# First three tiles half by half of W1, constants loaded first, weight units from tile 3 on

**Profiler page.** One profiled execution on the slowest core, in us unless ns is written; L12 is line 12 of the kernel. 1 busy time (PEld: TensorE's weight loads), 2 busy tenths in 40 slices (PEclk: granted clock), 3 DMA queues, 4 the chain that ended last, 5 costly groups with the idle time before them and its releaser, 6 DMA issues.

```text
span 1525.6 us, 29748 instructions; the slowest of 8 cores (1511.2 to 1525.6 us)
## 1 busy us (share of the span) xinstructions
PE 1376.4 (90%) x9385; PEld 828.2 (54%) x9447; DVE 1130.2 (74%) x2038; ACT 873.0 (57%) x1256; POOL 420.3 (28%) x502
## 2 busy tenths in 40 slices
PE   0559999999989986799999999999999999999998
PEld 0234444444444444566666666666666666666653
DVE  5445656777677537888888888888888888888883
ACT  1576664678777536655555555555555555555540
POOL 2111111121212000333334324324323333333335
PEclk9889999999999999999999999999999999999999
DMA  9999885577667231113322222232232232232132
GB/s 287 275 253 279 283 268 180 188 230 230 210 219 229 105 72 56 15 43 61 83 54 57 72 69 57 70 71 57 70 71 57 61 81 57 50 91 57 44 82 83
DMA packets 123513, 186.08 MB, mean 122 GB/s; under 512 B 76368, under 2 KB 76384, under 8 KB 123360
## 3 DMA queue, kind: packets, MB, share of 16 engines
q1 hardware_dynamic: 97776, 95.09, 20.2%
q10 hardware_dynamic: 20608, 71.31, 15.8%
q0 software_dynamic: 4976, 17.79, 6.8%
HBM read 141.05 MB, written 43.11 MB: 121 GB/s over the span
## 4 chain that ended last, share of the span: by engine, by line
PE 50%; DVE 23%; issue 10%; DMA 8%; ACT 5%; POOL 2%; DVEq 1%; ACTq 1%; SPq 0%; POOLq 0%
PE bk L490 19%; PE bk L507 9%; PE bk L509 6%; DMA stg<-fw1t 5%; DVE tapA L928 5%; DVE mx L947 4%; PE bT L509 3%; PE bk L433 3%; PE bk L434 3%; PE bk L474 2%; DVE ro L995 2%; PE bk L473 2%; ACT tapA L651 2%; DVE y L932 2%; DMA xr<-xin 1%
## 5 line engine op out<-in xcount | busy, mean ns | idle before, releaser
L490 PE MATMUL bk<-nTw,q 128*128 128x258 bf16 x4096 | 510.0, 274 | 27.6 <-DVE y L932 24.4
L490 PEld LDWEIGHTS bk<-nTw,q 128*128 128x128 fp8e4 x4096 | 394.6, 98 | 146.1 <-issue 42.0
L651 ACT ACTIVATE tapA<-bk,cb_c,cw_c 128x256 f32<-128x256 f32 x512 | 282.6, 559 | 319.5 <-PE bk L490 298.2
L507 PE MATMUL bk<-q,n2T 128*128 128x512 fp8e4 x1024 | 387.4, 378 | 2.7 <-DVE n2T L981 2.6
L928 DVE SCALAR_TENSOR_TENSOR tapA<-bk,cw_c,tapA 128x256 f32<-128x256 f32 x512 | 245.5, 479 | 81.5 <-ACT tapA L651 77.9
L932 DVE SCALAR_TENSOR_TENSOR y<-bk,cw_c,tapA 128x256 f32<-128x256 f32 x512 | 247.7, 484 | 63.9 <-DVE tapA L928 24.0
L390 POOL TENSOR_TENSOR qt<-h2a,s2b 128x1024 f32<-128x1024 f32 x64 | 151.0, 2364 | 403.8 <-DVE n2T L981 217.3
L390 POOL TENSOR_TENSOR qt<-h2b,s2b 128x1024 f32<-128x1024 f32 x64 | 152.4, 2392 | 271.2 <-DVE n2T L981 184.4
L434 PE MATMUL bk<-W1s,xnT 128*128 128x512 bf16 x526 | 202.9, 386 | 2.6 <-issue 2.4
L433 PE MATMUL bk<-W1s,xnT 128*128 128x512 bf16 x508 | 196.9, 388 | 0.1
L509 PE MATMUL bT<-q,n2T 128*128 128x512 fp8e4 x512 | 193.9, 379 | 0.0
(11 more groups left out here) (109 smaller groups left out, 1482.2 us busy)
## 6 DMA issues: line engine op xcount, KB each, us to landing
stg<-fw1t ACTq DMA_DIRECT2D x64, 512.0 KB, 6.9
stg<-fw2t ACTq DMA_DIRECT2D x64, 512.0 KB, 5.5
xr<-xin SPq DMA_DIRECT2D x33, 512.0 KB, 7.8
scr_r<-rt SPq DMA_DIRECT2D x32, 512.0 KB, 6.0
ro<-scr_r SPq DMA_DIRECT2D x32, 512.0 KB, 3.4
ro<-xin POOLq DMA_DIRECT2D x32, 512.0 KB, 5.7
out<-ro SPq DMA_DIRECT2D x32, 512.0 KB, 3.3
scr_n<-nT SPq DMA_DIRECT2D x33, 256.0 KB, 5.1
```

The lines of the kernel that those rows point to most:

```text
L490: i = e.matmul(bank[:, 0:258], q1[:, kc * HID + hc * 128:kc * HID + (hc + 1) * 128], nTw[:, o:o + 258], start=(kc == 0), stop=(kc == KC - 1))
L507: e.matmul(b0[:, 0:512], lhs, q2[:, hc * D:hc * D + 512], start=(hc == 0), stop=(hc == HC - 1))
L651: e.activation(tapA[:, (k % 3) * WIN:(k % 3 + 1) * WIN], bank[:, 1:1 + WIN], Act.Identity, bias=cbc[:, hc:hc + 1], scale=cwc[:, hc * 3 + 1 ...
```

**Timings so far.**

| | before |
|---|---|
| median of 3 runs | 1520.98 us (1519.6 to 1584.16) |
| profiled execution, its own time | 1527.42 us |
| its span (slowest of 8 cores) | 1525.6 us (1511.2 to 1525.6) |
| PE / DVE / ACT / POOL busy | 1376.4 / 1130.2 / 873.0 / 420.3 us |
| DMA | 186.08 MB |
| mean granted clock by core | 0.977 to 0.983 |

**Computes.**

```python
xn = _layernorm(x)                                  # x: (4, 8192, 1024)
# attention branch
h = einsum('btd,de->bte', xn, W1) + b1              # W1: 1024 x 2048
a, g = split(h, 2, axis=-1)
c = depthwise_conv(a * sigmoid(g), softmax(conv_shared_weight))   # 15 taps, 16 heads
A = einsum('btd,de->bte', c, W2) + b2               # W2: 1024 x 1024
# ffn branch: act_quant = per-row int8 rounding,
# weight_quant(w): s = 1/mean|w|, clip(round(w*s), -1, 1)/s
f = bit_linear(xn, w1)                              # w1: 4096 x 1024
f = silu(depthwise_conv1d(f, conv_w, conv_b))       # 3 taps
F = bit_linear(f, w2)                               # w2: 1024 x 4096
return x + A + F
```

**Modification.** The first three tiles are run in the order half 0 of tiles 0, 1, 2, then half 1 of tiles 0, 1, 2, each tile with two PSUM banks of its own, and one more transposed buffer for tile 2. Identity, bias and filter are loaded first on ACT's queue. The bias comes in as 128x16, is split in three bf16 parts, and goes through HBM (scr_b) into rows of brow; from it K = 32 matmuls on row groups replace the 128-row matmuls with the selecting matrix, and bsel is gone. The band matrix is assembled in SBUF and stored once, zeros included. mu units start in tile 3 (1, 3, then 5 per tile) over a ring of 8 buffers instead of 4, and 15 units (1 to 15) stay in SBUF for the second pass; the sum is in tile 18, qu runs 4 per tile from tile 19, and the last 8 units are done in the FFN steps k = 4 to 11. pe_f1 waits for the first 32 units only. In the conv, matmuls for the two heads of a pair alternate.

```diff
+def bg_units(p):
+    if 3 <= p < SUM_AT - 1:                 # SUM_AT = 18
+        i = sum(mu_step(t) for t in range(3, p))
+        return [("mu", u) for u in range(i, min(NU, i + mu_step(p)))]
+    if QU_FROM <= p < NT:                   # QU_FROM = 19, QU_STEP = 4
+        i = QU_STEP * (p - QU_FROM)
+        return [("qu", u) for u in range(i, i + QU_STEP)]
+    return []
+def mu_step(p):
+    return {3: 1, 4: 3}.get(p, 5)
+LEFT = list(range(QU_STEP * (NT - QU_FROM), NU))
...
 def sp(e):
         sp_x(e, 0)
-        for kc in range(0, KC, 2):
-            w1_load(e, 0, kc)
+        w1_load(e, 0, 0)
         sp_x(e, 1)
-        for kc in range(0, KC, 2):
+        w1_load(e, 0, 2)
+        w1_load(e, 0, 4)
+        sp_x(e, 2)
+        w1_load(e, 0, 6)
+        for kc in range(KC):
             w1_load(e, 1, kc)
...
 def pool(e):
         pool_rstd(e, 0)
+        e.wait_ge(v_bp, 1)
+        e.dma_start(out=scr_b..., in_=b1p...).then_inc(d_bs, 16)
         pool_rstd(e, 1)
+        e.wait_ge(d_bs, 16)
+        e.wait_ge(p_set, 2)
+        for i in range(3):
+            e.dma_start(out=brow[i:128:32, :], in_=scr_b[i].rearrange("(q c) -> q c", q=4)).then_inc(d_br, 16)
...
+    def w1_banks(p, s):
+        return (bk[2 * p], bk[2 * p + 1]) if p < 3 else (bk[2 * s], bk[2 * s + 1])
+    def pe_bias(e, p):
+        e.wait_ge(v_gl[1], p)
+        for b, q in ((0, 2), (1, 0), (2, 3), (3, 1)):
+            i = e.matmul(bk[b][:, 0:512], onesb[32 * q:32 * q + 32, :], brow[32 * q:32 * q + 32, :],
+                         start=(b >= 2), stop=(b < 2), skip_group_check=True)
+        i.then_inc(t_w[0], 1)
...
 def pe_conv(e, p, u):
         for cc in range(2):
-            for hp in range(2):
-                for j, (tau, lo, hi, o) in enumerate(...):
+            for j, (tau, lo, hi, o) in enumerate(...):
+                for hp in range(2):
                     i = e.matmul(bC[hp * 64:(hp + 1) * 64, ...], ...)
...
 def pe(e):
-        e.wait_ge(d_c, 48)
+        e.wait_ge(d_id, 16)
         pe_tx(e, 0)
-        pe_tn(e, 0)
-        for p in range(0, NT):
+        pe_tx(e, 1)
+        pe_w1(e, 0, 0, range(0, KC))
+        pe_bias_half(e, 0, 0)
+        pe_tn(e, 0)
+        pe_w1(e, 1, 0, range(0, KC))
...
+        pe_w1(e, 2, 1, range(0, KC))
+        pe_bias_half(e, 2, 1)
+        pe_tn(e, 3)
+        for p in range(3, NT):
...
 def pe_f1(e, k):
-            e.wait_ge(a_q, NU)
+            e.wait_ge(a_q, NU // 2)
...
 def act(e):
+            if 4 <= k < 4 + len(LEFT):
+                act_bg(e, "qu", LEFT[k - 4])
```

More of the change, by code:

```diff
@@ L44, with load_unit, load_slot, load_count @@
 NU = 64
-SLOTS = 4
-MU_STEP = 5
-QU_STEP = 4
[L48 to L58, removed]
+RING = 8
+KEPT = 16
+SUM_AT = 18
+QU_FROM = 19
+MU_ORDER = list(range(KEPT, NU)) + [0] + list(range(1, KEPT))
+QU_LOADS = [0] + list(range(KEPT, NU))
+N_LOADS = NU + len(QU_LOADS)
+def load_unit(n):
+    return MU_ORDER[n] if n < NU else QU_LOADS[n - NU]
+def load_slot(n):
+    if n < NU:
+        u = MU_ORDER[n]
+        if 1 <= u < KEPT:
+            return u - 8 if u >= 12 else 8 + u
+        return n % RING
+    r = n - NU
+    return r % 4 if r >= 33 else r % RING
+def load_count(n):
+    return sum(load_slot(m) == load_slot(n) for m in range(n + 1))
+def qu_load(u):
+    return MU_ORDER.index(u) if 1 <= u < KEPT else NU + QU_LOADS.index(u)
+def loads_after(u):
+    n0 = qu_load(u)
+    later = [n for n in range(n0 + 1, N_LOADS) if load_slot(n) == load_slot(n0)]
+    return later[:1]
+def bg_units(p):
[8 more added lines that the diff above has]
+    return {3: 1, 4: 3}.get(p, 5)
+QU_STEP = 4
+LEFT = list(range(QU_STEP * (NT - QU_FROM), NU))
 def build_nc():
@@ L152, in build_nc @@
     fmx = rt[:, 240:256]
[L153 to L157, removed]
+    b1f = rt[:, 256:272]
+    b1m = rt[:, 272:288]
+    b1p = rt[:, 288:312].bitcast(BF16)
+    stgb = stg[:].bitcast(BF16)
+    Zs = stgb[:, 0:NH * 143]
+    zrow = stgb[:, 4 * D:5 * D]
+    xT2 = convT[:, 0:D]
     f1bank = [bk[0], bk[1], bk[2]]
     f2bank = [(bk[3], bk[4]), (bk[5], bTf)]
-    d_c = sem("d_const")
+    d_c = sem("d_filter_in")
+    d_id = sem("d_identity")
+    d_b1 = sem("d_b1_in")
+    d_bs = sem("d_b1_parts_stored")
+    d_br = sem("d_bias_rows")
     d_cw = sem("d_cw_consts")
@@ L170, in build_nc @@
     d_n = [sem("d_n0"), sem("d_n1")]
-    d_bg = [sem(f"d_stage{i}") for i in range(SLOTS)]
+    d_bg = [sem(f"d_stage{i}") for i in range(8 + 12)]
     d_nw = [sem("d_win0"), sem("d_win1")]
@@ new lines, in sp @@
+        w1_load(e, 0, 4)
+        sp_x(e, 2)
+        w1_load(e, 0, 6)
+        for kc in range(KC):
+            w1_load(e, 1, kc)
+        sp_x(e, 3)
+        e.wait_ge(p_set, 4)
+        e.dma_start(out=scr_n[0], in_=zrow).then_inc(d_z, 16)
+        sp_n(e, 0)
+        e.wait_ge(v_f, 1)
+        e.dma_start(out=scr_T.rearrange("h (t c) -> t h c", c=143),
+                    in_=Zs.rearrange("p (h c) -> p h c", h=NH)).then_inc(d_t1, 16)
+        sp_x(e, 4)
+        sp_n(e, 1)
+        for kc in range(4):
+            w2_load(e, kc)
@@ L312, in sp @@
+        e.wait_ge(d_t1, 16)
+        e.dma_start(out=Tz[:].rearrange("p (h c) -> p h c", h=NH),
+                    in_=scr_T[:, 0:TW * 128].rearrange("h (t c) -> t h c", c=TW)).then_inc(d_t2, 16)
+        sp_x(e, 5)
+        for kc in range(4, KC):
+            w2_load(e, kc)
+        sp_n(e, 2)
+        sp_x(e, 6)
+        sp_n(e, 3)
+        sp_x(e, 7)
+        for p in range(3, 33):
             if is_w2(p - 1):
                 sp_r(e, p - 4)
-            if p + 4 < NT:
-                sp_x(e, p + 4)
+            if p + 5 < NT:
+                sp_x(e, p + 5)
@@ L424, in pe_w1, with pe_bias_half @@
                 e.wait_ge(a_xT, p + 1)
-                if p:
+                if p >= 3:
                     e.wait_ge(v_gl[s], p)
[L427 to L430, removed]
+                    e.wait_ge(v_gl[1], p - 2)
+                elif s == 1:
+                    e.wait_ge(v_gl[0], p + 1)
+            if p == 0:
+                w1_cast_wait(e, s, kc)
             lhs = xT[:, kc * 128:(kc + 1) * 128]
             w = W1s[:, kc * E2:(kc + 1) * E2]
[L433 to L439, removed]
+            first = kc == 0 and (s == 0 or p < 3)
+            end = p >= 3 and s == 1 and kc == KC - 1
+            e.matmul(g[:, 0:512], lhs, w[:, D + 512 * s:D + 512 * s + 512], start=first, stop=end,
+                     skip_group_check=True)
+            i = e.matmul(a[:, 0:512], lhs, w[:, 512 * s:512 * s + 512], start=first, stop=end,
+                         skip_group_check=True)
+        if p >= 3 and s == 1 and ks[-1] == KC - 1:
+            i.then_inc(t_w[1], 1)
+    def pe_bias_half(e, p, s):
+        if p == 0 and s == 0:
+            e.wait_ge(d_br, 48)
+            e.wait_ge(p_set, 1)
+        g, a = w1_banks(p, s)
+        for b, q in ((g, 2 + s), (a, s)):
+            i = e.matmul(b[:, 0:512], onesb[32 * q:32 * q + 32, :], brow[32 * q:32 * q + 32, :],
+                         start=False, stop=True, skip_group_check=True)
+        i.then_inc(t_w[s], 1)
+    def pe_bias(e, p):
[4 more added lines that the diff above has]
+        i.then_inc(t_w[0], 1)
     def pe_conv(e, p, u):
@@ L513, in pe @@
     def pe(e):
-        e.wait_ge(d_c, 48)
+        e.wait_ge(d_id, 16)
         pe_tx(e, 0)
+        pe_tx(e, 1)
+        pe_w1(e, 0, 0, range(0, KC))
+        pe_bias_half(e, 0, 0)
         pe_tn(e, 0)
-        for p in range(0, NT):
+        pe_w1(e, 1, 0, range(0, KC))
+        pe_bias_half(e, 1, 0)
+        pe_tn(e, 1)
+        pe_tx(e, 2)
+        pe_w1(e, 2, 0, range(0, KC))
+        pe_bias_half(e, 2, 0)
+        pe_tn(e, 2)
+        pe_w1(e, 0, 1, range(0, KC))
+        pe_bias_half(e, 0, 1)
+        pe_tx(e, 3)
+        pe_w1(e, 1, 1, range(0, KC))
+        pe_bias_half(e, 1, 1)
+        pe_w1(e, 2, 1, range(0, KC))
+        pe_bias_half(e, 2, 1)
+        pe_tn(e, 3)
+        for p in range(3, NT):
             nx = p + 1 < NT
@@ L584, in bg_load, with act_mu @@
             src = w2T_h[(u - 32) * 128:(u - 31) * 128, :]
-        e.dma_start(out=dst, in_=src).then_inc(d_bg[n % SLOTS], 16)
+        e.dma_start(out=slot_buf(load_slot(n)), in_=src).then_inc(d_bg[load_slot(n)], 16)
+    def act_mu(e, n):
+        buf = slot_buf(load_slot(n))
+        e.wait_ge(d_bg[load_slot(n)], 16 * load_count(n))
+        u = load_unit(n)
+        out = buf
+        if 1 <= u < KEPT:
+            out = land[0]
+            e.wait_ge(a_abs, n)
+        e.activation(out, buf, Act.Abs, accum_out=qsum[:, u:u + 1]).then_inc(a_abs, 1)
+        m = n + RING - 1
+        if n == 0:
+            e.wait_ge(v_w1, KC)
+            e.wait_ge(a_w1, KC)
+            for m in range(4, RING):
+                bg_load(e, m)
+        else:
+            e.wait_ge(a_abs, n)
+            if m == NU - KEPT + 1:
+                e.wait_ge(a_w2, KC)
+            if m < NU + 4:
+                bg_load(e, m)
     def act_bg(e, kind, u):
-        n = u if kind == "mu" else NU + u
```

(141 more changed lines are left out.)

171 lines of the change are left out of this document (81 added, 90 removed).

**Forecast.** The prediction took DMA and the order of work to bound the start, and PE tiles 3 to 32. Its terms: 1521 - 27 (start) - 17 (tiles) + 12 (first FFN steps) = 1489 us, range 1466 to 1510.

**Effect.** Run time went down by 2.4%.

The changed kernel takes 1485.24 us (median of 4 runs, 1484.11 to 1487.47), the kernel before 1522.26 us beside it; the ratio is 0.9764, 95% interval 0.9743 to 0.9786, or minus 36 us.

A forecast was written before the change was run, and what follows sets the result against it.

The forecast's parts named there:

- Start: Before tile 3: weight units held back, first bias matmuls near 40 us, tile 3 near 65 instead of shortly after 90: minus 27 us.
- Start, the reason: At the start: PE waits 33.5 us for xnb, which ACT makes in line behind W1 casts and W1, W2, weight units under way.
- Tiles 3 to 32: PE-limited tiles: bias and conv matmuls side by side save up to 1 us per tile, some taken back: minus 17 us.
- The bias: Tiles 3 to 32: four 32-row bias matmuls in different row groups, costing 0.9 us per tile before, may run side by side.
- The conv: Tiles 3 to 32: conv pairs in different column halves, costing 1.1 us per tile before, may run side by side.
- FFN steps: First FFN steps: eight quantization units move in, eight steps at 3.2 instead of 1.3 us, some slack used: plus 12 us.
- The way to the other side: Whole kernel: nothing side by side, bias rows near 60 us, late units cost 15 us: 1536 us; chance of slower 0.06.

**Why the prediction was right, and which terms were not.**

The forecast was 1489 us (1466 to 1510) from three terms: 27 us less at the start, 17 less in tiles 3 to 32, 12 more in the first FFN steps. Measured were 1485.2 us. At the median of the eight cores of the profiled executions the three are 20 less, 26 less and 10 more. That the total comes within 4 us is in part luck: the gain at the start was put 7 us too high and that in the tiles 9 us too low.

**The main cause** of the faster kernel is the shorter tile in tiles 3 to 32: 413.3 instead of 439.2 us for the 30 tiles, 26 us (32.5 on the slowest cores, of which the old one is an outlier), ahead of the 20 us at the start. Two edits make most of it. First, four 32-row bias matmuls in different row groups take 0.42 us together instead of 0.86 (0.44 x 30 = 13 us). With all four in one row group they take 1.06 us, the 30 tiles 13.3 us more and the kernel 15 us more (ratio 0.9865 instead of 0.9764); that is more than the old 0.86 us, so the part of it that counts here is an estimated 9 us. Second, DVE takes the layernorm statistics a tile earlier and no longer waits 2.1 us per tile for rstd, the reciprocal standard deviation that GpSimd makes of them. With the statistics put back to the end of the tile the 30 tiles take 12.9 us more and the kernel 15 us (0.9864). Up to 4 of the 26 us are left for the other new places in DVE's program, above all those of the additions to rt (the attention output with its bias); no run took these back alone. Only the first of the two edits was in the forecast.

**Start: right in kind, 27 forecast, 20 measured.** I put the start of tile 3 at 65 us instead of shortly after 90; it is 80.3 instead of 100.3. The constants were not the problem: the first bias matmuls run at 33.7 us and not near 40, without a wait for the bias rows (0.2 to 1.0 us in later runs). What I missed is a hole of 13.3 us: the band matrix is stored whole in pieces of 286 bytes and takes 18.5 us, with DMA at 58 GB/s; x of tile 4 goes out behind it and takes 19 us; DVE's program has this tile's statistics ahead of xn of tile 3, and behind that stand ACT's last W1 casts. With that load issued ahead of the store tile 3 starts at 74.1 us and the kernel takes 1482.4 us; DVE then waits 9.3 us for x of tile 5, so part of the hole has moved and is not closed. The Trainium skill (DMA: Bandwidth & Descriptors) puts the least transfer for line rate at 512 bytes; the trace agrees, with 58 GB/s against 244 and 294 in the stretches of 15 us on either side.

**Start, the reason.** The forecast put PE's 33.5 us of waiting for xnb (the bf16 copy of the normalized rows) down to ACT, in line behind casts and loads, weight units among them. That reading was wrong. 16.6 of the 33.5 us lie before PE's first instruction. The other 16.9 us are those of tile 1, and there ACT itself had been idle for 16.8 us, for DVE's xn; DVE had waited for x of tile 1, 22.1 us under way and issued behind four loads of W1. No weight unit had been issued yet (the first at 35.9 us). The changed kernel issues this x behind one of them: it takes 11.1 us, and the first W1 matmul comes at 27.7 instead of 37.6 us, 10 us earlier, which no later wait for a unit can explain.

From there on the units do count. With four unit-sized loads (2 MB) put back tile 3 starts 4.4 us later; the 14 of the old kernel's first 90 us would be an estimated 15 us at this price, which with the 10 us above is more than the 20 to be explained, so the parts do not simply add. Whether ACT's standing in line costs more than this DMA time is not shown. With its waits and passes put back as well tile 3 started no later, but ACT still idled for 16.1 us before xnb of tile 3, where up to that much lateness does not show. In the old trace the chain of work that ended last runs from 37 to 81 us through unit loads and ACT's passes over them, ACT waited 20.8 us for units in the first 105 us, and one wait of PE (3.3 us for xnT, at 66.7 us) ended right behind such a wait. The longest one, 15.7 us for nT at 88.6 us, had a third reason: DVE waited 13.6 us for the store of the rounded copy of tile 0, whose issue on SyncE's queue took 30.0 us (46.3 to 76.3 us), right behind the old store of the filter taps (60 KB, 39.6 us under way). That the band matrix is now stored in one piece may so be part of the gain; it was not run alone. Running half 0 of three tiles first, which gave the change its name, brings nothing: with tiles 0 to 2 one after the other the kernel takes 1483.5 to 1484.1 us.

**Tiles 3 to 32: the step that failed is the list of what changed there.** The forecast had bias and conv, at most 1 us per tile, cut to 17 us. The bias came as forecast. The Trainium skill (TensorE: Matmul & The Clock Gate, on packing small matmuls) says that 32-row matmuls in different row groups run at once; the trace agrees: 0.39 us for four against 1.03 us in one group. The conv did not come. The same section promises the like for outputs in different column groups, on which the forecast relied for the conv; here the trace does not agree, and the measurement decides: 16 conv matmuls take 0.47 us with the heads alternating and 0.49 without, and with the old order put back the ratio is 0.9770, no difference. Their 1136 columns at the 0.215 us that 512 columns take make an estimated 0.48 us, so nothing runs side by side in either order. In the place of the conv stood what I had seen in the diff and not priced, the moved statistics. The waits for rt (32 us) were counted only as something that would take gains back, when the question was why DVE is late: 25 us of waiting for rstd in 180 us. Most of these waits of PE also cost clock: behind five of the seven waits of 2.8 us between 300 and 490 us the matmuls ran 0.43 us apart at first (the 1.2 GHz level, 3 us long at 300 us), behind waits of 1.1 to 1.4 us in the changed kernel they did not, and the granted clock of 300 to 360 us went from 0.94 to 1.00. The waits and the clock make themselves felt in the tiles that quantize: with the statistics put back late, 11.8 of the 12.9 us are lost in tiles 19 to 30.

**FFN steps: 12 forecast, 10 measured.** Without the eight late units the kernel takes 9 us less, and the stretch from the first pe_f1 to the first pe_f2, 85.3 us before, takes 87.2 instead of 95.4 us at the median of the cores; 2 us of its growth stay open. ACT was the limit there, as forecast: in the changed kernel's 520 to 530 us it is busy for 10.0 of 10 us and PE for 3.4. From then on to the end nothing changed (891.1 and 890.8 us), so no late unit is made up for.

**The way to the other side** needed a late bias row and nothing running side by side; neither happened.

**What to carry to other kernels.**

Where an engine is the limit and yet waits a little in every tile, follow the wait one engine further: here PE waited for DVE because DVE waited for a short GpSimd chain whose input DVE itself had made too late, and moving one group of small instructions was worth as much as the matmul trick. Before calling an engine late, look at what it did itself in that time: here ACT, which PE waited for, was idle and waited for DVE. Price every reordering in a diff, also that which its description does not name, and expect the named part to be worth nothing until it is undone alone. At a start bound by DMA, look at how long each load is under way and which in-order engine stands before it: a load behind a store of small pieces held up three engines. Expect a shorter wait behind the one you remove: taking away a cause of 13.3 us gave 3 to 4 us. And compare stretches over all cores before you price them: one slow core made 32.5 us out of 26.

**What the runs showed of the hardware.**

- Four K = 32 matmuls of 512 columns in four row groups took 0.39 us in all, in one row group 1.03 us; the gap in front of them, to the matmuls of 128 rows, was 0.09 us in both.
- Conv matmuls with outputs in alternating halves of 64 columns of the array (135 and 7 moving columns) were no faster than one half after the other: 0.47 and 0.49 us for 16.
- Behind five of seven waits of 2.8 us (300 to 490 us, old kernel) the matmuls started 0.43 us apart, the 1.2 GHz level, once for 3 us; behind the other two, and behind six waits of 1.1 to 1.4 us in the changed kernel, they started 0.215 us apart at once.
- A 572 KB store in pieces of 286 bytes took 18.5 us, and a 512 KB load issued right behind it 19 us; the same load issued before it let tile 3 start 6 us earlier.
